# High and low parts of the experts' weights, interleaved column by column

**Trace summary.** The page is one execution under the profiler, slowest core; times in us unless marked ns, Lnnn a source line. Parts: engine busy times, 40 slices in busy tenths (PEclk is TensorE's granted clock), DMA queues, the critical chain, the costliest instruction groups (busy, mean ns, idle before and its releaser), DMA issues.

```text
span 200.9 us, 3346 instructions
## 1 busy us (share of the span) xinstructions
PE 195.8 (97%) x1192; PEld 160.7 (80%) x1192; DVE 136.6 (68%) x305; ACT 90.9 (45%) x187; POOL 5.0 (3%) x16
## 2 busy tenths in 40 slices
PE   8899999999999999999999999999999999999993
PEld 7755845636646769997998999999999999999993
DVE  0585544347348897697787788787787877878743
ACT  2342544405305665495545553544635446354440
POOL 7200000000000000000000000000000000000000
PEclk9999999999999999999999999999999999999999
DMA  6999999999999999500989593059269970000003
GB/s 219 406 414 409 403 404 370 414 410 394 412 408 413 408 413 418 222 2 3 29 212 155 121 231 15 3 194 156 12 230 121 29 30 0 0 3 0 0 3 91
DMA packets 11312, 41.09 MB, mean 204 GB/s; under 512 B 1376, under 2 KB 2592, under 8 KB 11296
## 3 DMA queue, kind: packets, MB, share of 16 engines
q1 hardware_dynamic: 11168, 40.76, 66.0%
q10 hardware_dynamic: 128, 0.11, 0.2%
HBM read 39.03 MB, written 0.46 MB: 197 GB/s over the span
## 4 chain that ended last, share of the span: by engine, by line
PE 94%; DMA 2%; ACT 1%; DVE 1%; issue 0%
PE scores L949 30%; PE ptb L987 18%; PE ob L1062 10%; PE scores L1090 10%; PE ob L949 8%; PE ptb L852 2%; DMA front<-xw 2%; PE mb L1050 2%; PE scores L852 1%; PE tail L1111 1%; PE ob L1073 1%; PE ptb L913 1%; ACT probs L469 1%; PE ptb L879 1%; DVE rows L845 1%; PE mb L870 1%
## 5 line engine op out<-in xcount | busy, mean ns | idle before, releaser
L496 ACT CAST hhi<-rows 128x448 fp32r<-128x448 f32 (+1 forms) x33 | 18.2, 555 | 49.5 <-DVE rows L778 47.7
L783 DVE TENSOR_TENSOR hlo<-rows,hhi 128x448 fp32r<-128x448 f32 (+1 forms) x33 | 20.1, 611 | 16.8 <-ACT hhi L496 16.2
L949 PE MATMUL scores<-x2hi,whi 128*128 128x448 f32 (+1 forms) x114 | 29.8, 343 | 0.0
L949 PE MATMUL scores<-x2hi,wlo 128*128 128x448 f32 (+1 forms) x114 | 29.3, 338 | 0.0
L949 PE MATMUL scores<-x2lo,whi 128*128 128x448 f32 (+1 forms) x114 | 29.2, 337 | 0.0
L667 DVE TENSOR_TENSOR wlo<-ring,whi 128x768 fp32r<-128x768 f32 x28 | 26.7, 956 | 2.6
L413 ACT CAST whi<-ring 128x768 fp32r<-128x768 f32 x28 | 23.2, 832 | 0.0
L987 PE MATMUL ptb<-hhi,whi 128*128 128x448 f32 x60 | 21.9, 364 | 0.0
L987 PE MATMUL ptb<-hhi,wlo 128*128 128x448 f32 x60 | 21.7, 362 | 0.0
L1062 PE MATMUL ob<-rows,probsT 125*56 125x256 f32 x192 | 21.7, 380 | 0.0
L987 PE MATMUL ptb<-hlo,whi 128*128 128x448 f32 x60 | 21.6, 361 | 0.0
(11 more groups left out here) (212 smaller groups left out, 260.6 us busy)
## 6 DMA issues: line engine op xcount, KB each, us to landing
rows<-ctx_n SPq DMA_DIRECT2D x24, 512.0 KB, 10.8
ring<-ctx_t SPq DMA_DIRECT2D x24, 500.0 KB, 7.1
ring<-wffn SPq DMA_DIRECT2D x14, 768.0 KB, 12.5
rows<-w32T SPq DMA_DIRECT2D x6, 224.0 KB, 11.4
front<-xw SPq DMA_DIRECT2D x1, 768.0 KB, 4.7
first<-wffn SPq DMA_DIRECT2D x1, 768.0 KB, 13.9
first<-wffn SPq DMA_DIRECT2D x2, 384.0 KB, 15.6
wkv<-wproj SPq DMA_DIRECT2D x1, 512.0 KB, 9.4
```

Of the source, the lines that this page charges most:

```text
L496: act.copy(hhi[u % 2][:, t], hid[u % 2][:, t]).then_inc(hhi_done, 1)
L783: dve.tensor_tensor(hlo[u % 2][:, t], hid[u % 2][:, t], hhi[u % 2][:, t].bitcast(F32), ALU.subtract).then_inc(hlo_done, 1)
L949: ins = mm(dst, w[k], xx[:, k, t], start=n == 0, stop=n == 3 * KD - 1)
```

**Timings so far.**

| what | value |
|---|---|
| median of 3 runs | 203.03 us |
| the profiled execution's own time | 202.72 us |
| its span | 200.9 us |
| PE, matmuls | 195.8 us busy (97%) |
| PEld, weight loads | 160.7 us (80%) |
| DVE (VectorE) | 136.6 us (68%) |
| ACT (ScalarE) | 90.9 us (45%) |
| TensorE clock granted | 1.0 of full speed |

**Computes.**

```python
x = x + xattn(layernorm(x), ctx, ctx, wq, wk, wv, wo)   # 1500 cached keys and 56 new ones
h = layernorm(x)
probs = softmax(h @ router_w.T)
w = top_p_weights(probs, 0.9)
for e in range(8):
    g = silu(h @ gate_w[e].T)
    u = h @ up_w[e].T
    y = g * u @ down_w[e].T
    out = out + y * w[:, e:e+1]
x = x + out
```

**Patch.** The four buffers become two of twice the size, one for even and one for odd experts. In each, the high part of a column stands in an even word and its low part in the odd word behind it, so `whi` and `wlo` are views with a step of two words (8 bytes). The first expert's raw weights lie in the first half of the odd experts' buffer, where the first two chunks of the second expert are split to; these two splits wait until the raw chunks there have been read. The other temporary tenants of the buffers (`xhi`, `xlo`, `kvhi`, `kvlo`) stay contiguous.

```diff
-        whi = [sb(f"whi{i}", [P, WCOLS], F32R) for i in range(2)]
+        wpair0 = sb("wpair0", [P, 2 * WCOLS], F32R)
         with nc.sbuf_tensor("first", [P, WCOLS], F32) as first:
             pass
-        wlo = [sb(f"wlo{i}", [P, WCOLS], F32R) for i in range(2)]
-        xhi, xlo = [w.rearrange("p (k t) -> p k t", k=KD) for w in (whi[1][:, 0:KD * TOK], whi[1][:, KD * TOK:2 * KD * TOK])]
-        kvhi, kvlo = [wlo[1][:, i * 2 * KD * D:(i + 1) * 2 * KD * D].rearrange("p (w k d) -> p w k d", w=2, k=KD)
-                      for i in range(2)]
+        wpair1 = sb("wpair1", [P, 2 * WCOLS], F32R)
+        whi, wlo = [[w[:, :].rearrange("p (c a) -> p c a", a=2)[:, :, i] for w in (wpair0, wpair1)] for i in range(2)]
+        xhi, xlo = [wpair1[:, i * KD * TOK:(i + 1) * KD * TOK].rearrange("p (k t) -> p k t", k=KD) for i in range(2)]
+        kvhi, kvlo = [wpair1[:, WCOLS + i * 2 * KD * D:WCOLS + (i + 1) * 2 * KD * D].rearrange(
+            "p (w k d) -> p w k d", w=2, k=KD) for i in range(2)]
...
             def split_hi(u):
 
                 weights_arrived(act, u)
+                if IC <= u < IC + 2:
+                    act.wait_ge(wlo_done, 2 * (u - IC + 1))
                 if u >= 2 * IC:
                     act.wait_ge(down_done, u - 2 * IC + 1)
                 act.copy(whi[u // IC % 2][:, chunk_cols(u)], packed(u)).then_inc(whi_done, 1)
```

**Forecast.** The prediction took TensorE to bound the kernel, with VectorE following almost as tightly. No instruction or byte is removed and an 8-byte step keeps the old rate, so the terms sum to zero: 203.1 us, range 202.5 to 210.0.

**After the run.** New time over old: 1.0201, so slower.

The change makes the kernel slower: 206.37 us (median of 4 runs, 206.27 to 206.99) against 202.83 us for the kernel before (median of 4 runs, 202.11 to 203.03). The ratio of the runs is 1.0201, 95% interval 1.0180 to 1.0223, which is about 4.1 us (3.7 to 4.5). The two medians as they stand lie 3.5 us apart, a little under that interval.

A forecast was written before the change was run, and what follows sets the result against it.

The forecast's parts named there:

- loads at half rate: TensorE's weight loads: at half rate 222 ns against 200, costing more still than the slower VectorE subtraction; slower overall 0.42.
- TensorE sets the pace: Full steps from about 98 us on: 18 matmuls return every 3.60 us, one every 200 ns, with no idle time.
- the accesses stream at the old rate: All accesses to the split weights: an 8-byte step keeps full rate, sum zero, 203.1 us; chance of same 0.50.
- the end could lengthen by 0 to 2 us: Last two down products: 24 moving operands of 256 columns, some 0.12 us each, could add 0 to 2 us.
- the weight loads have room: TensorE's weight loads: 111 ns each, read from the half steps, against 200 ns in a full step.
- The strongest way to slower: VectorE's subtraction losing half its rate: 0.96 to about 1.4 us, adding 8 us, 211 us in all; slower overall 0.42.
- the new waits of the fifth and sixth unit: Splits of the fifth and sixth unit: their new waits are met before they are reached; no cost.

**Why the prediction was right in its range and wrong in its likeliest case.**

The main cause of the 4.1 us is TensorE reading the weights with a step of two words, in two ways. Where the weights are the moving operand, in the 24 matmuls of the last two down products, each takes 228 ns instead of 117; with only those units interleaved the kernel took 2.1 us more than before. Where the weights are loaded as the stationary operand, every matmul of 448 columns comes 3.3 ns later (a step of 18 takes 3.66 instead of 3.60 us) and every one of 224 columns 7 ns later; with all but the last two units interleaved the kernel took 2.0 us more.

That 206.37 us lies inside the stated 202.5 to 210.0 us is in part luck. Of the costs that came, the end was sized at 2 us at most, or about 205 us in all, and a few nanoseconds on every load were not foreseen; the room above was there for a slower VectorE or for loads at half rate, and neither came.

- **That TensorE sets the pace**: right. It stayed 98% busy, and its own delays make up the loss: 0.6 us in the first expert's half steps (matmuls of 224 columns), 1.5 us in the full steps and 2.5 us at the end, in the traces.
- **That the accesses stream at the old rate, so that the sum is zero** (203.1 us as the likeliest): this is the step that failed. It held for VectorE, which took 959 ns instead of 957 for its subtraction. It did not hold for ScalarE's write (896 ns instead of 832), nor for weight loads (194 instead of 188), and least of all for TensorE's moving operand, which streams at about half rate: with the tokens interleaved instead, in a kernel with contiguous weights, matmuls of 448 columns went from 200 to 400 ns and the time from 202.6 to 277.1 us (a single run).
- **That the end could lengthen by 0 to 2 us**: the term was named, but taken as zero in the sum, and its top was too low by its own numbers. Doubling 24 matmuls of 0.12 us gives 2.9 us; the traces show 2.5.
- **That the weight loads have room** (111 ns at most against a spacing of 200): wrong as a way to count. Loads and matmuls are not a plain maximum here, since the spacing grew from 200 to 203 ns although a load (194 ns) stayed shorter than that. And the half steps, from which the 111 ns were read, were left out, though their matmuls came 111 ns apart and had no such room: they went to 118. The prediction counted about 560 loads; there are 612, and 3.3 ns on each of 516 matmuls of 448 columns (28 units of 12 and 30 of 6) and 7 ns on 96 of 224 columns make 2.4 us, against 2.1 us in the traces.
- **The strongest way to slower, VectorE's subtraction at half rate**: it did not happen, and neither did the one of loads so slow that they alone set 222 ns a matmul. Its price was also mis-sized: half the rate would make 1.92 us of 0.96, not 1.4, and the 211 us that it gave lay outside the stated range.
- **That the new waits of the fifth and sixth unit cost nothing**: supported. With everything contiguous but the last two units, waits and buffers kept, the steps ran at the old 3.60 us.

The 64 ns that ScalarE lost on each high part (832 to 896 ns) look like the cause of the longer step, since they fit its 0.06 us and VectorE waits for them. They are not. With odd experts contiguous and even ones interleaved, a step whose loads were contiguous took 3.60 us while an interleaved unit was being split, wait included, and a step with interleaved loads took 3.66 us while a contiguous one was. Within one step of that kernel, twelve matmuls with interleaved loads came 203 ns apart and the six with contiguous loads right behind them 200 ns. VectorE's wait only used up slack: in the 3.60 us step the next product started 0.88 us after the subtraction did, where the kernel before had 0.95.

The Trainium skill, SBUF — State Buffer, section "Door 1: The DMA port swizzle", says that a stride is free as long as two accesses fall in one 16-byte line, which it puts at 4 float32. A step of two float32 meets that, and VectorE's 959 against 957 ns agrees with it; ScalarE's write at 896 against 832 ns and TensorE's moving operand at 400 against 200 ns do not, and the measurement decides.

What stays open is why an interleaved load costs 3.3 ns beside 448 columns and 7 ns beside 224. The 7 ns are close to what a load itself grew by (188 to 194 ns), but no run here shows that the load sets the pace there. Nor did any run try another step or another type.

**What to carry to other kernels.**

Keep the innermost step of TensorE's moving operand at one element: with a step of two float32 words matmuls of 448 columns took 400 ns instead of 200. If two layouts of a stationary operand are to be compared, count the added spacing per matmul and not whether the load is shorter than the matmul, since 3 to 7 ns on each of 612 matmuls cost as much here (2.0 us) as doubling the last 24 (2.1 us). When a longer wait on one engine happens to fit the loss in time, move the two suspects to different steps before believing it.

**What the runs showed of the hardware.**

- A moving operand with a step of two float32 words took 0.89 ns a column at each width tried (200 ns for 224 columns, 228 for 256, 400 for 448), at a granted clock of 0.997 to 0.998 over the runs. Contiguous, 448 columns took 200 ns, 0.45 a column.
- An interleaved weight load (128 columns, step of two words) stayed nearly hidden: the spacing of matmuls rose by 3.3 ns at 448 columns and by 7 ns at 224, though the same step halved the moving side.
- ScalarE wrote 768 float32 with a step of two words in 896 ns instead of 832. VectorE read one operand and wrote its result with that step as fast as contiguous words (959 against 957 ns). The Trainium skill, Vector Engine (DVE) Microarchitecture Reference, section 5.2, says that a port keeps its full rate only for runs of at least two adjacent words. This case's trace differs: single words with a step of two ran as fast as contiguous ones.
